# Decay exponents from running sums by DMA, and the output projection moved out of the scan into the route

### What is the reference?

```python
# 64 heads of 8 channels (I = 512), chunks of 32 tokens
dA = (dt * A).reshape(b, c, CH, NH).transpose(0, 3, 1, 2)
A_cum = jnp.cumsum(dA, axis=-1)
Lmat = jnp.exp(_segsum(dA))               # exp(A_cum[l] - A_cum[s]) for l >= s, else 0
Y_diag = jnp.einsum('bclhn,bcshn,bhcls,bcshp->bclhp', Ccn, Bcn, Lmat, Xc)
...
state_decay = jnp.exp(A_cum)
Y_off = jnp.einsum('bclhn,bchpn,bhcl->bclhp', Ccn, prev_states, state_decay)
Y = (Y_diag + Y_off).reshape(b, t, NH, P) + D[None, None, :, None] * Xh
y = y * jax.nn.silu(gate)
y = y * jax.lax.rsqrt(jnp.mean(y * y, -1, keepdims=True) + EPS) * norm_weight
out = jnp.einsum('bti,hi->bth', y, out_proj_w)
return residual + out
...
x = x + _layernorm(attn)                  # then the router, the shared expert and 64 experts
```

### Which lines change?

`prepare` sums dA within each chunk on PE, with the heads as rows, and stores these running sums to DRAM. In the scan, SP loads for each tile nine pieces of them into two operand tiles, `by_begin` and `by_end`; one product of 52 rows then gives cum[l] - cum[s], and -2^24 where the mask is zero. The even chunk uses rows 0 to 51 and the odd one rows 64 to 115, and the two products are issued one behind the other. POOL's `stage` is gone; POOL now adds up the squares of y. y and its mean square leave the scan: y is stored to DRAM, and the route loads it, multiplies it with the output matrix and adds the layer input, group by group, four groups ahead.

```diff
 # prepare
-                for ch in range(CT):
-                    for h in range(HQ):
-                        dA = res["dA"][:, n * QT:(n + 1) * QT, :].rearrange("p a (g h) -> p a g h", h=HQ)[:, :, :, h]
-                        last = nc.tensor.matmul(ps_perm[CH * h:CH * h + CH, ch, :], c["ident"][:, CH * ch:CH * ch + CH], dA,
-                                                start=True, stop=True)
+                for g in (2 * n, 2 * n + 1):
...
+                    for t in range(GT):
+                        last = nc.tensor.matmul(ps_rows[:, t], res["dA"][:, g * GT + t, :], c["until"][:], start=True, stop=True)
 # scan, SP
+            def load_sums(n, q):
+
+                sp.dma_start(cum[:, q], cum_t[bass.ds(n, 1)].rearrange("a h t -> (a h) t")).then_inc(s[f"cum_loaded{q}"], 16)
+                for ch in range(CT):
+                    row = HALF * (ch % 2)
+                    sp.dma_start(by_end[row:row + HQ, q, ch // 2].rearrange("h (g l) -> h g l", g=HG),
+                                 cum_l[bass.ds(n, 1), ch].rearrange("a h g l -> (a h) g l")).then_inc(s[f"cum_loaded{q}"], 16)
+                    sp.dma_start(by_begin[row + HQ:row + HQ + HG, q, ch // 2].rearrange("g (h l) -> g h l", h=HQ),
+                                 cum_s[bass.ds(n, 1), ch].rearrange("a g h l -> (a g) h l")).then_inc(s[f"cum_loaded{q}"], 16)
+
+            def tile_round(n, q, ahead=True):
+                if ahead:
+                    sp.wait_ge(s["d3"], done(n))
+                    sp.wait_ge(s["e_sum"], done(n))
+                    load_sums(n + 2, q)
+                sp.wait_ge(s["y_gated"], done(n))
+                sp.dma_start(y_scan[bass.ds(n, 1)].rearrange("a p c -> (a p) c"), y[:, q]).then_inc(s[f"y_stored{q}"], 16)
+                for j in range(4):
+                    sp.dma_start(blank_rows[bass.ds(4 * n + j, 1)].rearrange("a p r -> (a p) r"),
+                                 kept["fill"][0:112].rearrange("p a b -> p (a b)")).then_inc(s["filled"], 16)
 # scan, PE
-                    nc.tensor.matmul(ring[ch % 2][:], c["later"][:], v[:, q, ch].rearrange("p a b -> p (a b)"),
+                for ch in chunks:
+                    rows = slice(HALF * (ch % 2), HALF * (ch % 2) + HQ + HG + CH)
+                    nc.tensor.matmul(ring[ch % 2][:], by_begin[rows, q, ch // 2], by_end[rows, q, ch // 2],
                                      start=True, stop=True).then_inc(s[f"d{ch}"], 1)
...
-                    last = nc.tensor.matmul(pd[:, b * 128:(b + 1) * 128], dst[:, q, b * 128:(b + 1) * 128],
-                                            c["until"][:], start=True, stop=True)
+                    last = nc.tensor.matmul(pd[:, b * 128:(b + 1) * 128], c["spread"][0:NH, b * 128:(b + 1) * 128],
+                                            cum[:, q], start=True, stop=True)
...
-            def project_out(n, q):
...
+            def square_sums(n, q):
...
+                nc.tensor.matmul(pc[:, 0:1], ysum[:, q], c["ones"][:, 0:1], start=True, stop=True).then_inc(s["sq_done"], 1)
 # scan, POOL
-            def stage(n, q):
...
+            def square_half_sums(n, q):
+
+                pool.wait_ge(s["y_sq"], done(n))
+                nc.gpsimd.tensor_tensor(half_sum[:], ysq[:, q, 0:2 * TILE], ysq[:, q, 2 * TILE:], ALU.add).then_inc(s["y_half"], 1)
+                pool.wait_ge(s["y_half"], done(n))
+                pool.wait_ge(s["sq_done"], done(n, 2))
+                nc.gpsimd.tensor_tensor(ysum[:, q], half_sum[:, 0:TILE], half_sum[:, TILE:], ALU.add).then_inc(s["y_sum"], 1)
 # scan, ACT and DVE: layer_input and add_input are gone; mean_square goes behind silu_gate
 # route, DVE
+            def attention(n):
...
+                dve.wait_ge(s["out"], GT * (n + 1))
+                dve.wait_ge(s["xl"], n + 1)
+                for t in range(GT):
+                    last = nc.vector.scalar_tensor_tensor(tok["xm"][:, n * GT + t, :], projected(n, t),
+                                                          tok["rms"][:, n * GT + t:n * GT + t + 1], tok["xm"][:, n * GT + t, :],
+                                                          ALU.mult, ALU.add)
+                last.then_inc(s["attn"], 1)
...
+            attention(0)
+            variance_a(0)
             nbias_a(0)
             second_input(0)
+            attention(1)
+            variance_a(1)
 # route, ACT: layer_input(n), four activations a group
 # route, PE
+            def project_out(n):
...
+                for t in range(GT):
+                    pe.wait_ge(y_loaded[t], 16 * (n + 1))
+                    for b in range(XB):
+                        last = nc.tensor.matmul(projected(n, t), yin[:, t, b * 128:(b + 1) * 128], c["w_out"][:, b, :],
+                                                start=(b == 0), stop=(b == XB - 1))
+                    last.then_inc(s["out"], 1)
...
+            for n in range(3):
+                project_out(n)
             transposes(0)
             logits(0)
+            project_out(3)
+            counts(0)
+            gate_up(0, 0)
+            gate_up(0, 1)
+            project_out(4)
+            gate_up(0, 2)
...
+            for n in range(1, NG):
+                gate_up(n, 0)
+                project_out(n + 4)
```

More of the change, by code:

```diff
@@ L75, in _, with prepare @@
                     dve.sem_clear(s)
-def prepare(nc, once, c, src, res, kept, x_tiles):
+def prepare(nc, once, c, src, res, kept, x_tiles, cum_rows):
     early = ("ident", "minus_half", "ln_w", "w_dt", "dt_bias", "a_log", "later", "whole0", "whole1")
-    late = ("w_xbc", "w_gate", "conv_b", "conv_w", "until32", "until32q", "until", "ones", "w_out", "norm_w", "skip")
+    late = ("w_xbc", "w_gate", "conv_b", "conv_w", "until32q", "until", "spread", "ones", "w_out", "norm_w", "skip")
     later = [name for name in src if name not in early + late]
@@ L134, in _ @@
                 sp.dma_start(c[name][:], src[name]).then_inc(s["later_loaded"], 16)
+            for g in range(NG):
+                sp.wait_ge(s["sums_kept"], g + 1)
+                sp.dma_start(cum_rows[:, g * GT * TILE:(g + 1) * GT * TILE],
+                             cum[:, g % 2]).then_inc(s[f"sums_stored{g % 2}"], 16)
             sp.wait_ge(s["late_loaded"], 16 * len(late))
             sp.wait_ge(s["later_loaded"], 16 * len(later))
+            for q in range(2):
+                sp.wait_ge(s[f"sums_stored{q}"], 16 * (NG // 2))
         @block.vector
@@ L291, in decay_exps @@
                     nc.scalar.activation(piece(name, n), ps[(3 * n + k) % 2][:], ACT.Exp).then_inc(s[f"exps{k}"], 1)
-                act.wait_ge(s["permuted"], n + 1)
-                for ch in range(CT):
-                    last = nc.scalar.activation(res["dAp"][:, ch, n * QT:(n + 1) * QT, :],
-                                                ps_perm[:, ch].rearrange("p (a b) -> p a b", a=QT), ACT.Copy)
-                last.then_inc(s["permuted_kept"], 1)
+                for g in (2 * n, 2 * n + 1):
+                    act.wait_ge(s["summed_rows"], g + 1)
+                    if g >= 2:
+                        act.wait_ge(s[f"sums_stored{g % 2}"], 16 * (g // 2))
+                    nc.scalar.activation(cum[:, g % 2], ps_rows[:].rearrange("h a b -> h (a b)"), ACT.Copy).then_inc(s["sums_kept"], 1)
             for name in early:
@@ L352, in decay_sums @@
                     nc.tensor.matmul(ps[i % 2][:], c[name][:], piece("dA", n), start=True, stop=True).then_inc(s[f"sums{k}"], 1)
-                if n:
-                    pe.wait_ge(s["permuted_kept"], n)
-                for ch in range(CT):
-                    for h in range(HQ):
-                        dA = res["dA"][:, n * QT:(n + 1) * QT, :].rearrange("p a (g h) -> p a g h", h=HQ)[:, :, :, h]
-                        last = nc.tensor.matmul(ps_perm[CH * h:CH * h + CH, ch, :], c["ident"][:, CH * ch:CH * ch + CH], dA,
-                                                start=True, stop=True)
-                last.then_inc(s["permuted"], 1)
+                pe.wait_ge(s["late_loaded"], 16 * len(late))
+                for g in (2 * n, 2 * n + 1):
+                    if g:
+                        pe.wait_ge(s["sums_kept"], g)
+                    for t in range(GT):
+                        last = nc.tensor.matmul(ps_rows[:, t], res["dA"][:, g * GT + t, :], c["until"][:], start=True, stop=True)
+                    last.then_inc(s["summed_rows"], 1)
             for g in range(NG + 4):
@@ L371, in _, with scan @@
                     decay_sums(3)
-def scan(nc, c, res, kept, x_tiles, x_rows):
+def scan(nc, c, res, kept, y_scan, x_rows, cum_rows):
     names = ("proj_x0 proj_xbc proj_gate tap0 tap0_older0 tap0_older1 conv0 tap1 tap1_older0 tap1_older1 conv taps_halo conv_tanh xbc gate_tanh gate turned_x turned_bc moved_bc b_kept "
-             "cb_done cb_masked masked_dA stage_dA "
+             "cb_done cb_masked cum_loaded0 cum_loaded1 "
              "d0 d1 d2 d3 e0 e1 e2 e3 m0 m1 m2 m3 x_dt x_dec spread y_diag e_sum e_exp y_off0 y_off1 "
```

(213 more changed lines are left out.)

51 lines of the change are left out of this document (17 added, 34 removed).

### What did one profiled run look like?

One profiled execution on the slowest core, in us unless ns is written; L12 is line 12 of the kernel. 1 busy time (PEld: TensorE's weight loads), 2 busy tenths in 40 slices (PEclk: granted clock), 3 DMA queues, 4 the chain that ended last, 5 costly groups with the idle time before them and its releaser, 6 DMA issues. The chain is left out here.

```text
span 1729.3 us, 42722 instructions
## 1 busy us (share of the span) xinstructions
PE 1444.2 (84%) x11754; PEld 1125.1 (65%) x11755; DVE 1172.8 (68%) x4493; ACT 784.8 (45%) x2166; POOL 655.5 (38%) x680
## 2 busy tenths in 40 slices
PE   4749999999999999994667683089999999999797
PEld 3637777777777777762344451078888888888686
DVE  3348998999899989974788874256666666666122
ACT  3537666666666666652322320034445554555011
POOL 5221223322222223311457776544444444444100
PEclk9979999999999999985888886589999999999899
DMA  4131332222223332211123222265656555565685
GB/s 136 48 98 59 114 116 101 97 97 97 97 97 114 115 110 97 97 50 49 65 101 115 102 110 104 81 189 179 182 179 188 178 181 178 180 182 152 214 296 202
DMA packets 103878, 222.55 MB, mean 129 GB/s; under 512 B 18707, under 2 KB 62357, under 8 KB 103829
## 3 DMA queue, kind: packets, MB, share of 16 engines
q1 hardware_dynamic: 47056, 127.15, 23.0%
q0 software_dynamic: 20352, 57.37, 8.8%
q10 hardware_dynamic: 36420, 37.44, 8.1%
HBM read 97.51 MB, written 124.39 MB: 128 GB/s over the span
## 5 line engine op out<-in xcount | busy, mean ns | idle before, releaser
L1530 POOL DMA_INDIRECT y_rows<-p_y,p_to x228 | 218.6, 959 | 262.0 <-ACT p_y L1689 173.9
L1580 PE MATMUL p_y<-p_w,p_hT 88*128 x912 | 234.8, 379 | 0.0
L1324 POOL DMA_INDIRECT x_rows<-row,scatter_to x192 | 189.6, 987 | 100.1 <-issue 56.5
L1663 ACT ACTIVATE p_th<-p_h 128x176 f32<-128x176 f32 x230 | 72.9, 317 | 300.0 <-DVE p_picked L1617 199.4
L704 POOL TENSOR_TENSOR small<-small,c_minus_half 128x1 f32<-128x1 f32 x32 | 17.6, 550 | 494.6 <-DVE small L823 494.6
L1562 PE MATMUL p_h<-p_w,p_xT 128*128 x920 | 191.0, 330 | 11.3 <-issue 4.7
L640 ACT ACTIVATE xbd<-xdt 32x128 f32<-32x128 f32 x512 | 157.1, 307 | 68.5 <-DVE xdt L770 62.9
L1633 DVE SCALAR_TENSOR_TENSOR p_h<-p_th,p_h 128x176 f32<-128x176 f32 x230 | 77.6, 338 | 135.8 <-ACT p_th L1663 135.6
L1580 PEld LDWEIGHTS p_y<-p_w,p_hT 88*128 88x128 f32 x912 | 154.9, 190 | 12.4
L1562 PEld LDWEIGHTS p_h<-p_w,p_xT 128*128 128x128 f32 x920 | 138.2, 190 | 37.9 <-issue 32.4
L724 DVE SCALAR_TENSOR_TENSOR acc<-xw,c_conv_w,acc 128x128 f32<-128x128 f32 x480 | 146.8, 356 | 22.4 <-ACT acc L609 17.9
(11 more groups left out here) (252 smaller groups left out, 3029.0 us busy)
## 6 DMA issues: line engine op xcount, KB each, us to landing
x_rows<-fill SPq DMA_DIRECT2D x128, 479.5 KB, 5.2
p_xe<-x_rows ACTq DMA_DIRECT2D x234, 137.0 KB
p_y<-y_rows SPq DMA_DIRECT2D x32, 768.0 KB, 5.5
p_w<-in_w SPq DMA_DIRECT2D x128, 176.0 KB
p_x<-in_x SPq DMA_DIRECT2D x16, 512.0 KB, 3.8
xin<-in_x SPq DMA_DIRECT2D x32, 128.0 KB, 2.1
out<-p_res ACTq DMA_DIRECT2D x8, 512.0 KB, 3.2
y_rows<-p_y,p_to POOLq DMA_INDIRECT x228
```

Of the source, the lines that this page charges most:

```text
L1324: nc.gpsimd.indirect_dma_start(tok["x_rows"], bass.IndirectOffsetOnAxis(ap=tok["scatter_to"][:, r, t, k:k + 1], axis=0), tok["row"][:, r, ...
L1530: pool.indirect_dma_start(y_rows, bass.IndirectOffsetOnAxis(ap=to[:, q], axis=0), ys[:, q], None)\
L1580: last = nc.tensor.matmul(ps_y[q % 2][:, 0:H], hT[:, q % 2, k * TILE:(k + 1) * TILE], w2[:, bass.ds(buffer, 1), k * H:(k + 1) * H].rearran ...
```

### How long did it take before?

| what | value |
|---|---|
| time, median of 3 runs | 1735.94 us (1733.84 to 1736.46) |
| the profiled execution: its time, and its span | 1731.17 us, 1729.3 us |
| PE, DVE, ACT, POOL busy over the span | 84%, 68%, 45%, 38% |
| scan, 130 to 700 us: PE, DVE, ACT, POOL busy of 570.0 us | 541.87, 509.22, 359.57, 155.79 us |
| route, 880 to 920 us: PE, DVE, ACT, POOL busy of 40.0 us | 31.25, 34.23, 12.47, 27.35 us |
| PE's granted clock, 130 to 700 / 800 to 840 / 880 to 920 us | 1.00 / 0.63 / 0.87 |
| `add_input` on DVE (L830), mean of one | 484 ns |
| the layer input on ACT (L651), mean of one | 600 ns |
| the scatter of one sixth of a tile on POOL (L1324) | 192 times, 987 ns, about 0.30 us between two |

### What did the forecast say?

The prediction took the scan to be bound by a ring of TensorE and VectorE, both nearly full. Its terms: 1736 - 90 + 17 + 5 + 4 + 3 = 1675 us, 8 times in 10 between 1642 and 1708 us.

### What happened to the run time?

The kernel now needs 1.9% more time.

The changed kernel takes 1768.9 us (median of 4 runs, 1766.77 to 1771.72) against 1734.89 us for the kernel before (1731.33 to 1736.46): a ratio of 1.0191, 95% interval 1.0165 to 1.0218. It is slower by 34 us. The profiled execution after spans 1769.6 us, the one before 1729.3 us.

The account below looks back on a forecast made before the run.

Parts of the forecast that it names:

- the scan would give back about 90 us: Scan, over 31 tiles: less work on both TensorE and VectorE was to save about 90 us.
- So PE can follow DVE: Scan: TensorE, losing the output product (8 x 0.24 us a tile) and most squares, was to keep up with VectorE's shorter round.
- VectorE's work in a tile would fall by about 3.0 us: Scan: copies were to lose about 2.3 us, neighbouring operations some 0.2 us, and the layer input's addition its 0.48 us.
- the four decay products would come near 2 us a tile: Scan, on TensorE: from 3.8 us a tile to near 2 us, if their two row halves run side by side.
- the sums would be there in time: Scan: the sums are loaded two tiles ahead, so no wait for them was expected.
- The costs outside the scan: Route and preparation: 17 us for the first scatter, 5 for later products, 4 for last fills, 3 for the sums.
- The first scatter: Route: put about 17 us later relative to the scan's end, behind y's store and load and the first products.
- The forecast wait of the first transposes for three groups of products: Route's start: the first transposes were to wait until three groups of output products were done; no separate size given.
- The later products: Route, after the first scatter: output products were to hide mostly behind the scatters, costing 5 us more.
- The fills and the store of y: The last fills, now queued behind y, were to cost 4 us.
- Preparation: Before and into the scan: preparing and loading the sums was to cost 3 us.
- The strongest way to a slower kernel: Late sums hold a tile at 20 us and half-clock route products push every scatter: about 1770 us; slower overall given 0.07.

### Why was the prediction wrong?

**The main cause.** The kernel became slower because the scan gave back nothing while preparation and route cost 38.8 us more. The scan gave back nothing because TensorE, relieved of the output product and of part of its decay products, stood idle 2.0 us in every tile, waiting for VectorE, and ran at about half its clock for the 7.9 us after it (granted clock 0.58 there, 1.00 in the scan before). Those instructions lie on the way to the next tile's x: they took 7.67 us from the second pair of decay sums to the squares' product, against 4.73 us at the full clock. The 2.94 us lost are the whole saving of a tile, which stayed at 20.44 us. With the idle time filled by products whose result nobody reads, and nothing else altered, the granted clock was 1.00, a tile took 17.50 us and the kernel 1682.97 us, 86 us less. With no work added and the next tile's gate projection moved into the idle time, the clock was again 1.00 and the kernel took 1664.28 us.

**That the scan would give back about 90 us: wrong.** It became 0.4 us longer. The step that failed is "So PE can follow DVE": that less work on TensorE lets it keep up with VectorE at unchanged durations. It kept up too well, ready 2.0 us before VectorE in each tile, and behind that wait the durations changed: the gate projection went from 2.05 to 2.81 us and the skip products from about 1.05 to 2.07 us. The prediction weighed the clock only for the route and not for the scan, where the profile before showed 1.00, with a steady wait of TensorE of 0.7 us a tile.

**That VectorE's work in a tile would fall by about 3.0 us: right in mechanism and size, but without effect on the time.** The four copies of B and C took 0.95 us together once POOL's masked products were gone, where they had taken 3.25 us: 2.3 us less, as forecast. VectorE was busy 15.49 us of a tile in the kernel with the filled wait, against 18.36 us before. The tile there took 17.50 us against 20.42 us before, 2.9 us less, and over 31 tiles that is the 90 us that were forecast; but the agreement is in part luck, since TensorE, with the products that nobody reads, was busy 17.29 us of that tile, and with the gate projection moved instead a tile took 16.9 us.

**That the four decay products would come near 2 us a tile: right at the full clock.** Two products in two halves of the rows took 1.13 us together, where two had taken 1.88 us; behind the wait the same pair took 2.08 us.

**That the sums would be there in time: right.** No wait of TensorE in the scan ended with their transfer; those before the decay sums ended with VectorE's weighing.

**The costs outside the scan: right in kind, too small by 10 us (29 us forecast, 38.8 us measured).** The first scatter came 19.7 us later after the route's first load, for 17 forecast: y has to be loaded (2.7 us) and multiplied for four tiles (9.0 us, in part at the half clock: 0.80 granted) and the layer input added (1.7 us) before the first norm can begin. The forecast wait of the first transposes for three groups of products did not occur: the products ended at 831.53 us, and the transposes began at 835.02 us, released by ScalarE. In its place VectorE came to the router's scores 5.2 us after TensorE had them (846.13 against 840.97 us; before, 0.04 us), busy with the sums and norms of the next groups. The later products were to cost 5 us and cost 10.0: POOL's scatters stand in one queue with the small powers of the norms, and POOL stood idle 5.04 and 3.54 us for those, and 12.37 and 8.83 us before scatters, between first and last scatter, against 10.87 and 8.83 us before. The fills and the store of y cost 2.1 us for 4. Preparation cost 7.0 us for 3: the second product of sums of each pair of groups waits 0.68 us for ACT to copy the first one out, TensorE ends its part 4.7 us later, and another 2.3 us pass up to the scan's first product; that they are the storing of the last sums is likely but not shown. These terms come from the two traces alone; none was undone by itself on the chip.

**The strongest way to a slower kernel** was named as late transfers of the sums with the route at the half clock, at about 1770 us. The time came out there, by another way: the transfers were in time, and the half clock struck in the scan.

### What carries over to other kernels?

When work is taken off an engine that is nearly full, ask where its idle time will then stand and not only how much shorter its sum is; on TensorE a wait of 2.0 us in each round cost 2.9 us in the instructions behind it. Look at the granted clock by stretches of one round: products of unchanged shape that take longer right after a wait are its mark. The cure is work that can be moved into the wait: the gate projection put there gave 1664.28 us, and even products that nobody reads gave 1682.97 us, against 1768.9 us with the wait left empty.

### What did the runs show of the hardware that was not expected?

TensorE's clock fell and rose within every tile of 20.4 us: 0.58 granted in the 7.9 us after an idle time of 2.0 us, 1.00 in the 8.5 us after that, again and again through the scan. The skip product's instruction, right behind the wait, took at least 421 ns in all 32 tiles, where before it took 272 to 275 ns. With the wait cut to 1.4 us a tile the clock of the scan was still 0.83; with steady waits of 0.7 us in the kernel before, and of up to 0.6 us in the kernel with the gate projection moved, it was 1.00. The Trainium skill, "TensorE: Matmul & The Clock Gate", section "HAM oscillation — how this bites in real kernels", describes a kernel whose TensorE waits once in each round of a loop and so starts every round at the lower clock; the trace agrees, with a wait of 2.0 us for VectorE in place of one for a transfer.

VectorE's copies of 64 x 64 elements took 0.19 us with POOL idle and 0.92 us beside POOL's products. Moving POOL's work away shortened VectorE's by more than the change took from VectorE itself: the layer input's addition was 0.48 us a tile, and the two copies of C alone lost about 1.5 us.
